# Scale and inverse scale of the x tiles on GpSimd (POOL) instead of VectorE, in a fused cross-attention and routed-transformer kernel

### What does this kernel compute?

```
def quant_dequant_act_1x128(x):            # blocks of 128 along K
    xb = x.reshape(E, M, K // BLK, BLK)
    amax = jnp.max(jnp.abs(xb), axis=-1, keepdims=True)
    safe = jnp.maximum(amax, ACT_EPS)
    q = (xb * (FP8_MAX / safe)).astype(jnp.float8_e4m3fn)
    return (q.astype(jnp.float32) * (safe / FP8_MAX)).reshape(E, M, K)
...
xq = quant_dequant_act_1x128(x)
wq = quant_dequant_weight_128x128(weight)
return jnp.einsum('emk,enk->emn', xq, wq)
...
x = x + jnp.tanh(g_xattn[0]) * _L0_xattn_ref(_layernorm(x, axis=-1), ctx_2048)
x = x + jnp.tanh(g_ffn[0]) * _L0_ffn_ref(_layernorm(x, axis=-1), ...)
```

### Which lines change?

The scale (maximum with a floor, times 1/448) and its inverse move from DVE, behind the block maximum, to POOL, in front of the multiply that uses the inverse. The inverse is a power of -1 with a broadcast column in place of a reciprocal. Each is one instruction of 128 x 8 elements for each x tile, 32 tiles in all.

```diff
--- before.py
+++ after.py
@@ -294,6 +294,10 @@
                         row_stats(r + 6)
                     if is_tile(r + 2):
                         i = (r + 2) % 2
+                        pool.wait_ge(S["x_amaxed"], r + 3)
+                        pool.tensor_scalar(x_scale[i][:, :], x_amax[i][:, :], ACT_FLOOR, 1.0 / FP8_MAX, ALU.max, ALU.mult).then_inc(S["x_scaled"], 1)
+                        pool.wait_ge(S["x_scaled"], r + 3)
+                        pool.tensor_tensor(x_inv[i][:, :], x_scale[i][:, :], minus_one[:, :].broadcast_to([P, KB]), ALU.pow).then_inc(S["x_inverse"], 1)
                         pool.wait_ge(S["x_inverse"], r + 3)
                         pool.tensor_tensor(blocks(xq[i][:, :]), blocks(xq[i][:, :]), spread(x_inv[i][:, :]), ALU.mult).then_inc(S["x_units"], 1)
 
@@ -385,10 +389,6 @@
                         i = (r + 2) % 2
                         dve.wait_ge(S["x_norm"], r + 3)
                         dve.tensor_reduce(x_amax[i][:, :], blocks(xq[i][:, :]), AX, ALU.max, apply_absolute_value=True).then_inc(S["x_amaxed"], 1)
-                        dve.wait_ge(S["x_amaxed"], r + 3)
-                        dve.tensor_scalar(x_scale[i][:, :], x_amax[i][:, :], ACT_FLOOR, 1.0 / FP8_MAX, ALU.max, ALU.mult).then_inc(S["x_scaled"], 1)
-                        dve.wait_ge(S["x_scaled"], r + 3)
-                        dve.reciprocal(x_inv[i][:, :], x_scale[i][:, :]).then_inc(S["x_inverse"], 1)
                     rank(ranked_in(r)[:2])
                     if closes_group(r + 14):
                         top_of_tiles((r + 14) // GROUP)
```

### Where does the old version spend its time?

The page is one execution under the profiler, slowest core; times in us unless marked ns, Lnnn a source line. Parts: engine busy times, 40 slices in busy tenths (PEclk is TensorE's granted clock), DMA queues, the critical chain, the costliest instruction groups (busy, mean ns, idle before and its releaser), DMA issues. The chain is left out here.

```text
span 1561.9 us, 19234 instructions
## 1 busy us (share of the span) xinstructions
PE 1363.7 (87%) x6486; PEld 1111.3 (71%) x6487; DVE 1005.6 (64%) x1406; ACT 700.6 (45%) x1226; POOL 687.1 (44%) x514
## 2 busy tenths in 40 slices
PE   1168989898898836999999989999999999999997
PEld 0056777776687624777777778888888888888886
DVE  6789999999888867776667734245656156235412
ACT  2467887888867663444433433233332122222210
POOL 3247767767754323222222224433434444344442
PEclk9999999999999968999999999999999999999999
DMA  3546666655442242111111134223233332323321
GB/s 148 175 157 223 213 217 225 214 198 199 160 151 100 89 163 68 54 55 54 54 54 54 54 122 122 81 81 107 81 107 89 99 102 86 107 82 106 100 88 54
DMA packets 179709, 183.26 MB, mean 117 GB/s; under 512 B 6040, under 2 KB 153536, under 8 KB 179648
## 3 DMA queue, kind: packets, MB, share of 16 engines
q1 hardware_dynamic: 177344, 174.11, 34.3%
q0 software_dynamic: 2304, 8.39, 1.5%
HBM read 146.82 MB, written 35.65 MB: 117 GB/s over the span
## 5 line engine op out<-in xcount | busy, mean ns | idle before, releaser
L626 POOL TENSOR_TENSOR w_rest<-w_staged,w_top 128x2048 fp32r<-128x2048 f32 x72 | 331.7, 4607 | 571.9 <-ACT w_top L622 571.9
L590 PE MATMUL ps_o<-w_hi,a_hi 128*128 128x512 f32 x512 | 212.4, 415 | 43.0 <-issue 42.9
L622 ACT ACTIVATE w_top<-w_staged 128x2048 fp32r<-128x2048 f32 x72 | 137.9, 1915 | 247.5 <-PE ps_d L1522 124.0
L590 PE MATMUL ps_o<-w_hi,a_lo 128*128 128x512 f32 x512 | 204.8, 400 | 0.0
L590 PE MATMUL ps_o<-w_lo,a_hi 128*128 128x512 f32 x512 | 204.8, 400 | 0.0
L1495 DVE TENSOR_TENSOR o_lo<-act_t,o_hi 128x512 f32 x32 | 142.9, 4464 | 36.3 <-ACT o_hi L1439 36.3
L590 PEld LDWEIGHTS ps_o<-w_hi,a_hi 128*128 128x128 f32 x512 | 99.3, 194 | 72.0 <-issue 54.0
L590 PEld LDWEIGHTS ps_o<-w_hi,a_lo 128*128 128x128 f32 x512 | 99.1, 193 | 21.5
L1185 PE MATMUL ps_proj<-h_hi,w_top 128*128 128x512 f32 x256 | 107.4, 420 | 6.1 <-DVE w_rot L1107 5.8
L590 PEld LDWEIGHTS ps_o<-w_lo,a_hi 128*128 128x128 f32 x512 | 99.1, 194 | 17.8
L1502 DVE TENSOR_TENSOR x_t<-x_t,ps_d 128x512 f32 x32 | 22.0, 687 | 133.3 <-PE ps_d L1522 133.3
(11 more groups left out here) (298 smaller groups left out, 3164.8 us busy)
## 6 DMA issues: line engine op xcount, KB each, us to landing
x_ahead<-in_x_dram SPq DMA_DIRECT2D x32, 512.0 KB, 3.3
x_ring<-in_x_dram SPq DMA_DIRECT2D x32, 512.0 KB, 3.2
hidden_dram<-hid SPq DMA_DIRECT2D x32, 512.0 KB, 3.5
out_dram<-x SPq DMA_DIRECT2D x32, 512.0 KB, 2.7
w_staged<-in_L_ffn_w_gate_dram SPq DMA_DIRECT2D x32, 512.0 KB, 4.0
w_staged<-in_L_ffn_w_up_dram SPq DMA_DIRECT2D x32, 512.0 KB, 5.0
w_staged<-in_L_ffn_w_down_dram SPq DMA_DIRECT2D x32, 512.0 KB, 4.1
c_ahead<-in_ctx_dram SPq DMA_DIRECT2D x26, 512.0 KB, 3.3
```

The source lines that it names most:

```text
L590: last = pe.matmul(ps_o[i][:, cols], left[i][:, k, :], right[w][:, k, cols], start=n % (3 * KB) == 0, stop=n % (3 * KB) == 3 * KB - 1)
L622: act.activation(self.hi[slot][:, :, :], self.staged[slot][:, :, :], ACT.Copy).then_inc(self.hi_ready, 1)
L626: pool.tensor_tensor(self.lo[slot][:, :, :], self.staged[slot][:, :, :], self.hi[slot][:, :, :].bitcast(F32), ALU.subtract).then_inc(self. ...
```

### What were the times without the change?

| what | value |
|---|---|
| median of three runs | 1564.75 us (1563.79 to 1565.22) |
| the profiled execution | 1563.61 us, span 1561.9 us |
| PE busy | 1363.7 us, 87% |
| DVE busy | 1005.6 us, 64% |
| ACT busy | 700.6 us, 45% |
| POOL busy | 687.1 us, 44% |

### Did it help?

New time over old: 1.0252, so slower.

The changed kernel takes 1604.26 us (median of four runs, 1602.18 to 1605.45) against 1564.57 us (the kernel before, now median of four runs): a ratio of 1.0252, 95% interval 1.0235 to 1.027. It is slower by 39.7 us. The profiled execution took 1605.45 us, its span is 1603.7 us.

The account below looks back on a forecast made before the run. It took a loop through POOL, not busy DVE, as the bound in steps with a context tile. Some 22 steps at 1.6 to 1.8 us add 35 to 40, less 3 us returned: about 1599 us, range 1580 to 1609.

Parts of the forecast that it names:

- The forecast's terms: POOL, steps with a context tile: scale 0.2, power 1.63, hand-over 0.1, less 0.34 us idle; about 1.6 to 1.8 us.
- The way to the other side: On POOL: eight power columns cost hardly more than one, L298 takes 1.90 us; about 1561 us; chance of faster 0.04.

### Why was the prediction right, and where two of its terms were off?

**Main cause.** The change made the kernel 39.7 us slower, 1604.26 against 1564.57 us, because it lengthened a closed loop. In each step with a context tile the x multiply, POOL's product of an x tile with its inverse scale, releases ACT's magnitude, that releases DVE's rounding, that releases POOL's other multiplies, and the next x multiply comes last on POOL. The power of 128 x 8 elements, which forms the inverse, now stands on POOL in front of it and takes 1.66 us. With a product of the same shape in its place (0.20 us), the ordinary step, one without the statistics of four tiles, fell from 16.18 to 14.73 us, the full 1.45, and the kernel to 1578.43 us. The rest of the ordinary step's loss of 1.81 us is the scale, 0.25 us when undisturbed, and 0.26 of hand-overs, less the 0.34 us for which POOL stood idle before. POOL is also held up by VectorE's score product (L400, a row times the router's weights, summed), but in these steps by as much after as before (0.85 and 0.87 us); only in the steps with statistics is that wait new. It could have been avoided: with the same two instructions put ahead of the context multiply, POOL's product of a context tile with its inverse scale, the score product ran beside the power and the kernel took 1585.05 us.

**VectorE's load was not the bound.** The forecast said that DVE, busy 38.6 of 40 us, was padded by a wait and that the loop went through POOL. That was right. DVE's scale, 1.80 us in the ordinary step of the kernel before, takes 0.17 us there in the first steps, where POOL stands idle beside it:

```profile
80.64 0.17 DVE L389 TENSOR_SCALAR x_scale<-x_amax 128x8 f32<-128x8 f32 x1
```

Two full microseconds a step were taken off DVE and it turned into waiting: its idle time in front of the rounding rose from 0.44 to 2.61 us a step. With both instructions off DVE and the power replaced by the 0.20 us product, the kernel was still 15.1 us slower than the kernel before beside it. With the power alone on POOL and the scale still on DVE, 1.81 us long as before, it took 1599.74 us, 36.4 above the kernel before.

POOL's busy time is padded as well, in all five kernels. Two small statistics instructions on the loop, L278 and L280, take about 1.29 and 1.54 us up to r = 17, where DVE's two rounding passes over a context tile run beside them, and 0.19 and 0.55 us from r = 23 on. The forecast took this stretch of POOL for work without a wait; since it is the same before and after, it doesn't bear on the difference. That DVE's rounding of the context tile holds them is inferred from the overlap, not tested.

**The power's price.** The forecast drew a straight line through 0.55 us for one column and 1.01 for four, to 1.63 for eight (the line gives 1.62); measured 1.66. For the reading of POOL's spans, the Trainium skill (Perfetto Trace Analysis, section GPSIMD Engine Instruction) advises timing POOL by the spacing of starts and not by the reported duration; here both agree, 1.46 us by the durations of power and product and 1.45 by the spacing of the steps.

**The hold moves and does not vanish.** The forecast had the score product start as the context multiply ends and hold up the scale instead of the x multiply. That was right: the scale took 1.10 us, against 0.25 in steps where nothing stood beside it, while the x multiply fell from 2.77 to 1.90. The Trainium skill (SBUF — State Buffer, section Who interferes with whom) says that a VectorE instruction with two inputs in SBUF contends with a GpSimd instruction that reads SBUF, and that the order of issue decides which of the two blocks; the scale, issued behind the score product and held for about 0.85 us, agrees with it.

**The ordinary step.** The forecast's terms add up to 1.59 us a step, which it widened to 1.6 to 1.8; measured 1.81. Most of what the terms lack is the hand-overs, 0.26 us where 0.1 was put; the scale took 0.25 for 0.2 and the power 1.66 for 1.63.

**First miss: the steps with statistics.** The forecast took some 22 steps as alike, 35 to 40 us in all. 23 steps lost 47.7 us, since the six that also work out the statistics of four tiles lost 2.2 to 3.3 us each, 2.9 on average. Before, the score product in five of them ran beside the small power of the statistics and the x multiply took an undisturbed 1.89 us, so there was no wait to be moved. After, it starts as the context multiply ends, some 0.5 us earlier against POOL's work than before, and the first statistics instruction takes 1.18 us in place of 0.20: a new wait on the loop. In the sixth (r = 21) that instruction took 1.18 us before too, and the step lost the least. With the scale left on DVE the wait did not come up in the four of these steps from r = 5 to r = 17; the one measured at r = 13 lost 1.57 us, where an ordinary step lost 1.52.

**Second miss: what comes back later.** The forecast gave 3 us back in the last steps; 8.9 us came back from the last context step to the end. The two misses partly cancel: up to r = 21 the kernel fell behind by some 13 us more than forecast (50.7 us against 35 to 40), and some 6 us more than forecast came back. That 1599 us lies so close to 1604.26 is in part luck. With a product in place of the power nothing came back (16.9 us behind at r = 21, 17.0 at the end), with the pair ahead of the context multiply 9.2, with the power alone 5.2. Most of the return lies between the x multiply of r = 25 and the last matmul of the stage, and it goes with TensorE's pauses and its granted clock there:

| kernel | stretch, us | granted clock | TensorE's pauses over 2 us |
|---|---|---|---|
| before | 89.8 | 0.94 | 3 |
| product in place of the power | 86.4 | 0.94 | 3 |
| power alone on POOL | 84.5 | 0.94 | 2 |
| pair ahead of the context multiply | 79.4 | 0.98 | 1 |
| changed kernel | 78.0 | 1.00 | none |

In the kernel before TensorE stood still three times, for 2.7 to 3.0 us, and ran at the lower of its two levels (1.2 GHz) for about 3 us behind each of these pauses; in the changed kernel its longest pause was 1.4 us and the clock stayed at the upper level. Each of the three pauses ended 0.1 us behind DVE's subtraction (L405), which forms the low part of the x operand, and in each of these steps the x multiply had come just ahead of DVE's comparison of scores (L56), which then took 1.9 to 2.1 us. In the changed kernel the pair puts the x multiply behind the comparison. The step r = 29, before and after (TensorE's pause at its end is 3.02 us before and 0.92 after):

```profile
523.32 2.07 POOL L298 TENSOR_TENSOR xq<-xq,x_inv 128x1024 f32<-128x1024 f32 x1 [1.07 <-DVE x_inv L391]
523.55 2.12 DVE L56 TENSOR_SCALAR c_q<-shared_row,scores 128x512 bf16<-128x512 f32 x1
528.25 1.22 DVE L405 TENSOR_TENSOR a_lo<-ps_t,a_hi 128x1024 fp32r<-128x1024 f32 x1
529.57 0.47 PE L590 MATMUL ps_o<-w_hi,a_hi 128*128 128x512 f32 x1 [3.02 <-issue]
```

```profile
568.00 0.48 DVE L56 TENSOR_SCALAR c_q<-shared_row,scores 128x512 bf16<-128x512 f32 x1
570.07 2.81 POOL L302 TENSOR_TENSOR xq<-xq,x_inv 128x1024 f32<-128x1024 f32 x1
571.05 1.22 DVE L405 TENSOR_TENSOR a_lo<-ps_t,a_hi 128x1024 fp32r<-128x1024 f32 x1
```

That isn't the whole of it: with the pair ahead of the context multiply and with the power alone no comparison was drawn out in front of the long pauses. What sets the return thus stays open. No run isolated it, and each figure is from one execution, while the four runs with the power alone differ by 4.4 us.

**The way to the other side** was a power hardly dearer than one column, with the score product beside it and an x multiply ending no later than before. The power was not cheap; and even with a 0.20 us product in its place the score product held up the scale for 0.85 us and the step stayed 0.36 us longer than before.

### What carries over to other kernels?

Ask of a busy engine whether its busy time contains waits, and follow the loop of releases over one step: here a 1.8 us instruction on 128 x 8 elements was a wait in disguise (0.17 us where nothing held it up), and taking it off the busy engine gained nothing. Work that moves to an engine is paid by that engine's own price for the operation (a power on POOL grew with its columns, 0.55, 1.01 and 1.66 us for 1, 4 and 8) and by what the freed engine then collides with. Cost the step of each kind by itself: the one step in four with extra work lost 2.9 us on average where the others lost 1.8.

### What did the runs show of the hardware?

In these runs a power that was already running on POOL did not hold up VectorE's score product, and was not held up by it. With the pair ahead of the context multiply the score product started 0.43 us into the power and took 1.23 us, the power its usual 1.66; in the kernel before they overlapped likewise, 1.20 beside 1.01 us. Issued just behind the score product, though, the same power took 2.55 us. The Trainium skill (SBUF — State Buffer, section SBUF: two separate sides) says that, of a VectorE instruction with two inputs in SBUF and a GpSimd instruction that reads SBUF, the one that starts first has the shared ports for its whole instruction and the other blocks. By that the score product would have waited for the power's end; for a power in front the measurement goes against it, for one behind it agrees.
